# Attention with a projection, in one launch: V of a key tile moved ahead of P.V of pair 0, y in idle halves of other buffers, x loaded at once

## The chip, the core and the metric

The kernel runs on one core of one Trainium2 chip. The metric is the device time of one execution in microseconds (us). The median of three runs is compared; lower is better.

## The reference, cut to what matters

`x` is (4, 512, 64, 64) in fp32: 4 batches, 512 channels, N = 4096 positions. CI is 128.

```python
q = einsum('oc,bcn->bon', wq, x) + bq          # (4, 128, 4096); k and v in the same way
energy = einsum('bci,bcj->bij', q, k)          # 4096 x 4096 for each batch
attn = softmax(energy, axis=-1)
out = einsum('bcj,bij->bci', v, attn)
x1 = einsum('oc,bcn->bon', wo, out) + bo + x   # back to 512 channels, with the residual
# four blocks of 128 channels, each with its own 128x128 matrix wc[i]:
y = gelu(x1 + blockwise(x1, wc))               # (4, 512, 64, 64)
```

## The kernel before, in words

The queries are cut into 32 chunks of 512 positions (`QC`), 8 for each batch. There is one *period* g for each chunk. A period runs over 16 *pairs* p of key tiles (2 x 128 keys); a pass of that loop is called a slot here. In slot p TensorE computes the scores of pair p for the *next* chunk (`scores(p, g+1)`, below S(p)) and then P.V of pair p-1 for the present one (`values(p-1, g)`, below PV(p-1)). Most products are made of three fp32r matmuls of high and low parts (`split_product`, L479 to L481), so that each exponential is also needed as a high part and a rest.

The other engines follow pair by pair:

- ScalarE (ACT) copies the scores from PSUM to SBUF (`save`), takes the exponentials for the high parts (`exp_hi`: one instruction for both halves of an even pair, one for an odd pair) and once more into PSUM (`exp_whole`: tile 0 and 1 of an even pair, tile 2 of an odd one), and for the second half of odd pairs into `odd_nat`.
- VectorE (DVE) keeps the running maximum of the scores of the next chunk (`running_max(p)`, L1023 for p = 0, L1026 after), subtracts the high part from the exponential to get the rest (`rest_of_split`, L1041), and keeps the sum.
- GpSimd (POOL) subtracts the maximum of the present chunk from the saved scores, and keeps a second sum (`native_sum`).

PSUM holds the scores of two pairs (`s_ps`), so S(p) waits until `running_max(p-2)` is done (`max_done`). PV(p) waits for `rest_of_split` of its tiles (`p_lo_done`).

In the first 24 periods (g < 24, `project`) TensorE also makes V, K and Q of chunk n = g + 8. V takes four tiles k of 128 keys (`project_v`, L510, fp32), K and Q four channel parts each. V(0) stands at the head of slot 2, V(1) to V(3) after PV in slots 3 to 5, K and Q in slots 7 to 9 and 11 to 13. ACT splits x of chunk n part by part in slots 2 to 5 and saves V in slot 5 (`new_values`), and DVE makes the rest of V ahead of its slot 6 work (L1017).

At the end of a period come the four channel parts of y of the chunk before (`layer2(c)`, with Gelu on ACT into `y_buf[c]`), between them the transposes and broadcasts of the maximum and of the sum, and then PV(15). ACT ends with the last Gelu, loads the table of the exponential (a small exponential at L844), and begins the next period.

`x_raw` holds x of chunk n. Its parts 0 and 1 are also `y_buf[0]` and `y_buf[1]`, so x of the next chunk can be loaded into them only after y was stored. In periods 1 to 8 the second layer reads x unsplit (`raw=True`), which is loaded once more into `x_raw` in slot 10; later it reads the split x that was kept in DRAM.

All DMAs are issued by SyncE (SP) in one queue, in the order of the program. At the end of period g the order for g > 8 is: x parts 2 and 3; store of y 0; q of chunk g+2; store of y 1; x part 0; store of y 2; x part 1; store of y 3 (L345 is a store, L324 an x part, L264 and L265 q).

Of the kernel before, what the change touches and what calls it, by code (L numbers as in the profile page):

```python
# [5 lines left out]
def attention_conv_kernel(nc: bass.Bass, x: bass.AP, wq: bass.AP, bq: bass.AP, wk: bass.AP,  # L6
# [16 lines left out]
    P = 128  # L23
# [24 lines left out]
              for part in ("nat", "hi", "lo")]  # L48
    vn_dram = nc.dram_tensor("v_nat_scratch", [G, P, P], fp32, kind="Internal").ap()

    ctx = ExitStack()
    with ctx:
# [49 lines left out]
        y_buf = [x_raw[:, 0, :], x_raw[:, 1, :], stage_hi[:, :].bitcast(fp32), stage_lo[:, :].bitcast(fp32)]  # L102
# [7 lines left out]
        max_all = sb("max_all", [P, QC])  # L110
        sum_sb = sb("sum_sb", [P, QC])
# [46 lines left out]
        xs_spilled = sem("xs_spilled")  # L158
        m_split_hi = sem("m_split_hi")
# [48 lines left out]
        V_AT = 2  # L208
# [5 lines left out]
        Y_LOAD_AT = 10  # L214
# [22 lines left out]
        def _(sp):  # L237
# [76 lines left out]
            def load_xk_part(g, c):  # L314

                n = g + CHUNKS
                if c < 2:
                    sp.wait_ge(y_stored[c], 16 * (g - 1))
                elif g - 1 <= CHUNKS:
                    sp.wait_ge(y_ready, CT * (g - 2) + c + 1)  # L320
                else:
                    sp.wait_ge(vx_ready, n)
                    sp.wait_ge(xs_lo_done, CT * (n - 1) + c + 1)
                sp.dma_start(x_raw[:, c, :], x_part(n, c)).then_inc(xk_loaded[c], 16)  # L324

            def load_xk(g):

                n = g + CHUNKS
                for c in range(CT):
                    if g == 1:  # L330
                        sp.wait_ge(vx_ready, n)
                        sp.wait_ge(xs_lo_done, CT * (n - 1) + c + 1)
                    sp.dma_start(x_raw[:, c, :], x_part(n, c)).then_inc(xk_loaded[c], 16)

            def load_xy(m):

                for c in range(CT):
                    n = m + 1 + CHUNKS
                    sp.wait_ge(vx_ready, n + 1)
                    sp.wait_ge(xs_lo_done, CT * n + c + 1)  # L340
                    sp.dma_start(x_raw[:, c, :], x_part(m, c)).then_inc(xy_loaded[c], 16)
# [6 lines left out]
            def period(g):  # L348
# [4 lines left out]
                if g < 2:  # L353
                    load_xk(g)
                if t == 0 and g:
# [30 lines left out]
                following = 0 < g < G - CHUNKS - 1  # L386
                if following and g > CHUNKS:
                    load_xk_part(g + 1, 2)
                    load_xk_part(g + 1, 3)
                if g:  # L390
                    store(g - 1, 0, y_buf[0])
                if g + 2 < G:
                    load_q(g + 2)
                if g:
                    store(g - 1, 1, y_buf[1])
                if following:
                    load_xk_part(g + 1, 0)
                    if g <= CHUNKS:
                        load_xk_part(g + 1, 2)
                if g:  # L400
                    store(g - 1, 2, y_buf[2])
                if following:
                    load_xk_part(g + 1, 1)
                    if g <= CHUNKS:
                        load_xk_part(g + 1, 3)
                if g:
                    store(g - 1, 3, y_buf[3])
# [40 lines left out]
        def _(pe):  # L448
# [116 lines left out]
            def period(g, first=False, ahead=True, project=True, new_k=None, new_v=None, raw=False,  # L565
# [3 lines left out]
                for p in range(PAIRS):  # L569
                    if project and p == V_AT:  # L570
                        for c in range(CT):
                            pe.wait_ge(xk_loaded[c], 16 * (g + 1))
                        pe.wait_ge(q_lo_done, n)
                        if y:
                            pe.wait_ge(y_saved, START + CT * (g - 1))
                        project_v(0, x_raw, w_ps)
# [12 lines left out]
                    if p:  # L589
                        if p == 1 and y:  # L590
# [4 lines left out]
                    if project and V_AT < p < V_AT + PT:  # L595
                        project_v(p - V_AT, x_raw, w_ps)
# [126 lines left out]
        def _(act):  # L723
# [22 lines left out]
            def exp_hi(p, g, first, last=False):  # L746
# [20 lines left out]

            def exp_whole(p, g, first):
                for i, h in tiles(p):
                    if not first or i >= 2:  # L770
                        act.wait_ge(sums_done, TILES * g + i - 1)
                    elif i == 0:
# [393 lines left out]
```

## Time and profile before

| what | value |
|---|---|
| median of 3 runs | 2106.74 us (2106.42 to 2106.96) |
| the profiled execution: its own time, its span | 2107.38 us, 2105.6 us |
| mean granted clock of TensorE | 0.997 |
| periods 8, 10 and 25, from sum broadcast to sum broadcast | 63.90, 63.44, 56.72 us |
| busy share PE, DVE, ACT, POOL | 97%, 87%, 84%, 81% |

The periods are counted from the start of L562 on TensorE. Period 8 is one with raw x, period 10 one with split x, period 25 one without projections. Matmuls are pipelined: one of 512 columns is shown with about 0.39 us, while the next begins 0.23 us later. So a short wait does not show as idle time of TensorE; it is read from start to start.

### The profile page before, as it was taken

To read this page: it belongs to the slowest core of one execution; us is meant where nothing else is said; L and a number is where in the kernel's file an instruction comes from. 1 tells how busy PE (TensorE), PEld (TensorE's weight loads), DVE (VectorE), ACT (ScalarE), POOL (GpSimd) and SP (SyncE) were. 2 spreads that over 40 slices of the span, in tenths; PEclk is the share of its full clock that TensorE was granted. 3 is DMA by queue.
4 is the path that set the end of the run, shared out by engine and by line. 5 is a ranking of instruction groups with operands and counts; after the bars stand their busy time and mean duration, and the time that the engine had idled before them with its cause. 6 is when DMAs were issued, how large, how long until landed. Compare 5 with 4: busy or idle time off the path is not lost.

```text
span 2105.6 us, 31713 instructions
## 1 busy us (share of the span) xinstructions
PE 2048.8 (97%) x8908; PEld 1553.3 (74%) x8908; DVE 1827.8 (87%) x2397; ACT 1774.0 (84%) x2622; POOL 1711.1 (81%) x959
## 2 busy tenths in 40 slices
PE   8999999999999999999999999999999999999997
PEld 7877777777777777777777777777777776777764
DVE  3378889888888888888988898888898999999997
ACT  4477889888889888889888888888888888888886
POOL 3378888988889888889887789888889888888884
PEclk9999999999999999999999999999999999999999
DMA  5212332324553334443456432344454422222212
GB/s 185 81 56 93 130 138 88 120 77 150 197 192 107 111 117 150 158 145 106 145 184 204 159 126 99 102 158 149 163 171 160 152 70 70 70 70 70 70 42 98
DMA packets 130661, 259.51 MB, mean 123 GB/s; under 512 B 15024, under 2 KB 34480, under 8 KB 124208
## 3 DMA queue, kind: packets, MB, share of 16 engines
q1 hardware_dynamic: 130608, 258.80, 37.1%
q8 instruction: 34, 0.56, 0.1%
q14 instruction: 19, 0.16, 0.0%
HBM read 134.22 MB, written 124.52 MB: 123 GB/s over the span
## 4 chain that ended last, share of the span: by engine, by line
PE 71%; DVE 12%; issue 9%; ACT 5%; DMA 2%; POOL 1%; SPq 1%; ACTq 0%; DVEq 0%; POOLq 0%
PE s_ps L479 8%; PE s_ps L480 8%; PE s_ps L481 8%; PE pv_ps L530 7%; PE pv_ps L479 6%; PE pv_ps L480 6%; PE pv_ps L481 6%; DVE sum_sb L1049 4%; PE w_ps L510 4%; PE w_ps L479 3%; PE w_ps L481 3%; PE w_ps L480 3%; DVE max_sb L1026 3%; DVE even_lo L1041 3%; PE s_ps L552 1%
## 5 line engine op out<-in xcount | busy, mean ns | idle before, releaser
L928 POOL TENSOR_TENSOR s_sb<-s_sb,max_all 128x1024 f32<-128x1024 f32 x474 | 1136.0, 2418 | 0.0
L1026 DVE TENSOR_TENSOR max_sb<-s_ps,max_sb 128x1024 f32<-128x1024 f32 x480 | 583.1, 1215 | 36.7 <-ACT s_sb L744 30.2
L744 ACT ACTIVATE s_sb<-s_ps 128x1024 f32<-128x1024 f32 x512 | 526.2, 1028 | 91.0 <-PE s_ps L481 38.3
L1049 DVE TENSOR_TENSOR sum_sb<-p_ps,sum_sb 128x512 f32<-128x512 f32 x736 | 499.2, 678 | 0.0
L479 PE MATMUL s_ps<-q_hi,k_lo 128*128 128x512 f32 x1024 | 487.0, 476 | 10.2 <-DVE max_sb L1023 5.3
L775 ACT ACTIVATE p_ps<-s_sb 128x512 f32<-128x512 f32 x768 | 435.7, 592 | 1.7 <-DVE sum_sb L1049 1.7
L481 PE MATMUL s_ps<-q_hi,k_hi 128*128 128x512 f32 x1024 | 402.7, 393 | 0.0
L480 PE MATMUL s_ps<-q_lo,k_hi 128*128 128x512 f32 x1024 | 402.5, 393 | 0.0
L1041 DVE TENSOR_TENSOR even_lo<-p_ps,even_hi 128x512 fp32r<-128x512 f32 x512 | 348.7, 681 | 59.5 <-ACT p_ps L775 59.4
L914 POOL TENSOR_TENSOR rsum_all<-odd_nat,rsum_all 128x512 f32<-128x512 f32 x224 | 294.9, 1316 | 106.8 <-ACT odd_nat L779 106.8
L479 PEld LDWEIGHTS s_ps<-q_hi,k_lo 128*128 128x128 f32 x1024 | 192.6, 188 | 109.4 <-issue 36.2
L530 PE MATMUL pv_ps<-odd_nat,v_nat 128*128 128x512 f32 x512 | 262.1, 593 | 0.0
L764 ACT ACTIVATE even_hi<-s_sb 128x1024 fp32r<-128x1024 f32 x224 | 236.3, 1055 | 19.8 <-PE pv_ps L481 19.6
L925 POOL TENSOR_TENSOR s_sb<-s_sb,max_all 128x512 f32<-128x512 f32 x64 | 80.7, 1282 | 209.0 <-ACT max_all L789 209.0
L480 PEld LDWEIGHTS s_ps<-q_lo,k_hi 128*128 128x128 f32 x1024 | 192.9, 188 | 71.7 <-issue 41.3
L479 PE MATMUL pv_ps<-even_hi,v_lo 128*128 128x512 f32 x512 | 207.8, 406 | 21.9 <-DVE even_lo L1041 21.9
L481 PEld LDWEIGHTS s_ps<-q_hi,k_hi 128*128 128x128 f32 x1024 | 192.1, 188 | 43.1
L480 PE MATMUL pv_ps<-even_lo,v_hi 128*128 128x512 f32 x512 | 200.6, 392 | 0.0
L481 PE MATMUL pv_ps<-even_hi,v_hi 128*128 128x512 f32 x512 | 200.2, 391 | 0.0
L766 ACT ACTIVATE odd_hi<-s_sb 128x512 fp32r<-128x512 f32 x256 | 160.1, 625 | 30.7 <-POOL s_sb L928 15.9
L1041 DVE TENSOR_TENSOR odd_lo<-p_ps,odd_hi 128x512 fp32r<-128x512 f32 x256 | 173.6, 678 | 5.8 <-ACT p_ps L775 5.7
L779 ACT ACTIVATE odd_nat<-s_sb 128x512 f32<-128x512 f32 x256 | 158.7, 620 | 0.0
(175 smaller groups left out, 3191.7 us busy)
## 6 DMA issues: line engine op xcount, KB each, us to landing
x_raw<-in_x_dram SPq DMA_DIRECT2D x128, 256.0 KB, 5.4
xs_hi_scratch<-xs_hi SPq DMA_DIRECT2D x24, 1024.0 KB, 4.4
xs_lo_scratch<-xs_lo SPq DMA_DIRECT2D x24, 1024.0 KB, 7.2
xs_hi<-xs_hi_scratch SPq DMA_DIRECT2D x92, 256.0 KB, 4.9
xs_lo<-xs_lo_scratch SPq DMA_DIRECT2D x92, 256.0 KB, 5.8
out_dram<-x_raw SPq DMA_DIRECT2D x62, 256.0 KB, 3.5
q_hi_scratch<-stage_hi SPq DMA_DIRECT2D x31, 256.0 KB, 2.2
q_lo_scratch<-stage_lo SPq DMA_DIRECT2D x31, 256.0 KB, 2.6
```

The source lines that it names most:

```text
L479: pe.matmul(o, a_lo, b_hi, start=start, stop=False)
L480: pe.matmul(o, a_hi, b_lo, start=False, stop=False)
L481: return pe.matmul(o, a_hi, b_hi, start=False, stop=stop)
L530: mm = pe.matmul(pv_ps[:, :], v_nat[:, p // 2, :], odd_nat[:, p // 2 % 2, :], start=False, stop=(p == LAST))
L744: act.activation(s_sb[:, p, :, :], s_ps[:, p % 2, :, :], ACT.Copy).then_inc(s_saved, 1)
L764: act.activation(even_hi[:, :, :], s_sb[:, p, :, :], ACT.Exp)
L775: act.activation(p_ps[:, i % 2, :], s_sb[:, p, h, :], ACT.Exp).then_inc(exps_done, 1)
L914: pool.tensor_tensor(nat_sum[:, :], odd_nat[:, k % 2, :], nat_sum[:, :], ALU.add)\
L928: pool.tensor_tensor(s_sb[:, p, :, :], s_sb[:, p, :, :], max_all[:, None, :].broadcast_to([P, 2, QC]), ALU.subtract)\
L1026: dve.tensor_tensor(max_sb[:, :, :], s_ps[:, p % 2, :, :], max_sb[:, :, :], ALU.max)\
L1041: dve.tensor_tensor(lo, p_ps[:, i % 2, :], hi.bitcast(fp32), ALU.subtract)\
L1049: dve.tensor_tensor(sum_sb[:, :], p_ps[:, i % 2, :], sum_sb[:, :], ALU.add)\
```

## The change

- **V.** V(0) moves from the head of slot 2 to slot 1, between S(1) and PV(0). V(1) moves from slot 3 to the head of slot 2, V(2) and V(3) from slots 4 and 5 to slots 3 and 4.
- **y.** `y_buf[0]` becomes a half of `odd_nat`, `y_buf[1]` a half of `max_sb`. This adds waits: Gelu 0 waits for the native sum of the period, Gelu 1 for the folded maximum (`max_folded`), the exponential of pair 1 for the store of y 0, and `running_max(0)` for the store of y 1. In the last period the old places are used.
- **x.** All four parts of x of the next chunk are loaded together, ahead of the store of y 0 and so ahead of q in SP's queue. In periods 1 to 8 the second layer reads raw x from `xs_hi`, into which SP loads it in slots 12 to 14 from a copy in DRAM (`x0_dram`); SP makes that copy from x at the start of periods 0 to 7, DRAM to DRAM, 1 MB each.
- **Exponentials.** In pair 0 the exponential of tile 0 into PSUM comes ahead of the high part of the second half, and of the wait for that half's subtraction.

```diff
+    x0_dram = nc.dram_tensor("x0_scratch", [CHUNKS, P, CT, QC], fp32, kind="Internal").ap()
-        y_buf = [x_raw[:, 0, :], x_raw[:, 1, :], stage_hi[:, :].bitcast(fp32), stage_lo[:, :].bitcast(fp32)]
+        y_buf = [odd_nat[:, 0, :], max_sb[:, 1, :], stage_hi[:, :].bitcast(fp32), stage_lo[:, :].bitcast(fp32)]
+        y_buf_tail = [x_raw[:, 0, :], x_raw[:, 1, :], y_buf[2], y_buf[3]]
...
-        V_AT = 2
+        V_AHEAD_VALUES = (0,)
+        V_AHEAD_SCORES = (1,)
+        V_LATE = {3: (2,), 4: (3,)}
...
             def load_xs(m, c, project):
...
+                if m < CHUNKS:
+                    sp.wait_ge(x0_copied, 16 * (m + 1))
+                    sp.dma_start(xs_hi[:, c, :].bitcast(fp32), x0_dram[m, :, c, :]).then_inc(xy_loaded[c], 16)
+                    return
...
+            def load_xk(g):
                 n = g + CHUNKS
+                if g:
                     sp.wait_ge(vx_ready, n)
+                    sp.wait_ge(xs_lo_done, CT * n)
                 for c in range(CT):
                     sp.dma_start(x_raw[:, c, :], x_part(n, c)).then_inc(xk_loaded[c], 16)
...
-                if g < 2:
+                if g == 0:
                     load_xk(g)
+                if g < CHUNKS:
+                    sp.dma_start(x0_dram[g], x_v[:, 0, :, g * QC:(g + 1) * QC]).then_inc(x0_copied, 16)
...
-                    if 0 < g <= CHUNKS and p == Y_LOAD_AT:
-                        load_xy(g - 1)
-                    if g > CHUNKS and project and p in XS_IN_AT:
+                    if g and project and p in XS_IN_AT:
...
+                if g < G - CHUNKS - 1:
+                    load_xk(g + 1)
                 if g:
-                    store(g - 1, 0, y_buf[0])
+                    store(g - 1, 0, y_of[0])
                 if g + 2 < G:
                     load_q(g + 2)
...
             # TensorE, raw layer 2
-                    pe.matmul(to, M_nat[:, c, :], x_raw[:, c, :], start=True, stop=False)
+                    pe.matmul(to, M_nat[:, c, :], xs_hi[:, c, :].bitcast(fp32), start=True, stop=False)
             # TensorE, slot p
+                    if project and p == 2:
+                        for k in V_AHEAD_SCORES:
+                            project_v(k, x_raw, w_ps)
                     if ahead:
...
                         scores(p, g + 1)
                     if p:
+                        if project and p == 1:
+                            for c in range(CT):
+                                pe.wait_ge(xk_loaded[c], 16 * (g + 1))
...
+                            for k in V_AHEAD_VALUES:
+                                project_v(k, x_raw, w_ps)
...
                         values(p - 1, g)
+                    if project and p in V_LATE:
+                        for k in V_LATE[p]:
+                            project_v(k, x_raw, w_ps)
             # ScalarE, exp_hi of pair 0
                     act.activation(even_hi[:, 0, :], s_sb[:, 0, 0, :], ACT.Exp)
+                    exp_tile(0, 0, 0, g, first)
             # ScalarE, exp_whole
+                    if p == 1 and not first:
+                        act.wait_ge(y_stored[0], 16 * (g - 1))
             # ScalarE, end of a period
+                    act.wait_ge(natsum_done, CHUNKS * (g + 1) - 1)
                     for c in range(CT - 1):
+                        if c == 1:
+                            act.wait_ge(max_folded, g + 2)
             # VectorE, running_max
                 if p == 0:
+                    if y_of is not None:
+                        dve.wait_ge(y_stored[1], 16 * y_of)
```

## Rows read from the trace of the kernel before

**Rows 1.** The page, part 1: busy time, share of the span and instructions.

```profile
PE 2048.8 (97%) x8908; PEld 1553.3 (74%) x8908; DVE 1827.8 (87%) x2397; ACT 1774.0 (84%) x2622; POOL 1711.1 (81%) x959
```

**Rows 2.** Timeline of PE, slots 0 to 2 of period 11: start, duration, instruction.

```profile
820.79 0.79 PE L479 MATMUL s_ps<-q_hi,k_lo 128*128 128x512 f32 x1
...
823.73 0.39 PE L481 MATMUL s_ps<-q_hi,k_hi 128*128 128x512 f32 x1
824.36 0.50 PE L479 MATMUL pv_ps<-even_hi,v_lo 128*128 128x512 f32 x1 [0.24 <-DVE even_lo L1041]
...
827.28 0.50 PE L479 MATMUL s_ps<-q_hi,k_lo 128*128 128x512 f32 x1
```

**Rows 3.** Chain that ended last, slots 1 and 2 of period 10: start, us, what.

```profile
762.60 0.23 PE pv_ps L480
...
763.06 0.89 PE w_ps L510 x8
```

**Rows 4.** Timeline of ACT, end of period 10 and start of period 11.

```profile
819.84 0.69 ACT L785 ACTIVATE stage_lo<-w_ps,y_bias 128x512 f32<-128x512 f32 x1 [1.26 <-PE w_ps L481]
...
821.95 0.62 ACT L754 ACTIVATE even_hi<-s_sb 128x512 fp32r<-128x512 f32 x1
...
822.99 1.10 ACT L775 ACTIVATE p_ps<-s_sb 128x512 f32<-128x512 f32 x2
```

**Rows 5.** Windows, period 11: stretch, length, PE, PEld, DVE, ACT, POOL busy, PEclk, DMA, GB/s.

```profile
821.95:843.60 21.65, 21.20 (x104) 16.70 (x103) 18.81 (x26) 20.99 (x35) 21.65 (x12) 1.00 0.06 23
```

**Rows 6.** Timeline of DVE, slots 0 to 6 of period 11.

```profile
823.61 0.69 DVE L1041 TENSOR_TENSOR even_lo<-p_ps,even_hi 128x512 fp32r<-128x512 f32 x1 [0.91 <-ACT p_ps L775]
...
826.01 1.21 DVE L1023 COPY max_sb<-s_ps 128x1024 f32<-128x1024 f32 x1
...
843.69 0.56 DVE L1017 TENSOR_TENSOR stage_lo<-w_ps,stage_hi 128x384 fp32r<-128x384 f32 x1 [0.86 <-ACT stage_nat L740]
...
846.56 1.21 DVE L1026 TENSOR_TENSOR max_sb<-s_ps,max_sb 128x1024 f32<-128x1024 f32 x1
```

**Rows 7.** Timeline of PEld, the first weights of S(8) in period 11.

```profile
847.82 0.19 PEld L479 LDWEIGHTS s_ps<-q_hi,k_lo 128*128 128x128 f32 x1 [0.30 <-DVE max_sb L1026]
```

**Rows 8.** Timeline of PE, the first matmul of S(8) in periods 2 and 23.

```profile
273.73 0.50 PE L479 MATMUL s_ps<-q_hi,k_lo 128*128 128x512 f32 x1
...
1611.94 0.50 PE L479 MATMUL s_ps<-q_hi,k_lo 128*128 128x512 f32 x1
```

**Rows 9.** Timeline of SP's queue, end of period 10.

```profile
810.47 0.88 SPq L324 DMA_DIRECT2D x_raw<-in_x_dram  x2
814.47 0.34 SPq L345 DMA_DIRECT2D out_dram<-x_raw  x1
...
815.34 0.44 SPq L265 DMA_DIRECT2D q_lo<-q_lo_scratch  x1
```

**Rows 10.** DMA view, 804 to 824 us: bytes and rate; issues, KB each, us to landing.

```profile
DMA packets 2790, 5.09 MB, mean 254 GB/s; under 512 B 313, under 2 KB 313, under 8 KB 2789
...
x_raw<-in_x_dram SPq DMA_DIRECT2D x4, 256.0 KB, 4.8
...
q_lo<-q_lo_scratch SPq DMA_DIRECT2D x1, 256.0 KB, 4.5
```

**Rows 11.** Timeline of SP's queue and of PE, period 0.

```profile
118.19 1.94 SPq L333 DMA_DIRECT2D x_raw<-in_x_dram  x4
...
125.97 0.50 PE L479 MATMUL s_ps<-q_hi,k_lo 128*128 128x512 f32 x1
```

**Rows 12.** The tile x_raw, 118 to 126 us: its DMAs.

```profile
DMA to landing us min/median/max: 4.1/4.3/4.6
```

**Rows 13.** Timeline of PE, slots 0 to 2 of period 16.

```profile
1140.71 0.50 PE L479 MATMUL s_ps<-q_hi,k_lo 128*128 128x512 f32 x1 [1.25 <-DMA q_lo<-q_lo_scratch]
...
1146.20 1.13 PE L510 MATMUL w_ps<-wvT,x_raw 128*128 128x128 f32 x8 [1.12 <-issue]
```

**Rows 14.** Timeline of DVE, slot 2 of period 25, one without projections.

```profile
1714.23 0.69 DVE L1041 TENSOR_TENSOR even_lo<-p_ps,even_hi 128x512 fp32r<-128x512 f32 x1 [0.21 <-ACT p_ps L775]
```

More of the change, by code:

```diff
@@ L158, in attention_conv_kernel @@
         xs_spilled = sem("xs_spilled")
+        x0_copied = sem("x0_copied")
         m_split_hi = sem("m_split_hi")
@@ L207, in attention_conv_kernel @@
         LOADS2 = 2 + CT
-        V_AT = 2
+        V_AHEAD_VALUES = (0,)
+        V_AHEAD_SCORES = (1,)
+        V_LATE = {3: (2,), 4: (3,)}
+        XS_HI_AT = 2
         V_OUT_AT = 5
@@ L213, in attention_conv_kernel @@
         Q_OUT_AT = 13
-        Y_LOAD_AT = 10
         XS_OUT_AT = 9
@@ L385, in period @@
                     sp.dma_start(x_last_lo.bitcast(fp32), xs_dram[1][g]).then_inc(x_last_loaded, 16)
[L386 to L389, printed above, removed]
+                y_of = y_buf if g < G - 1 else y_buf_tail
+                if g < G - CHUNKS - 1:
+                    load_xk(g + 1)
                 if g:
-                    store(g - 1, 0, y_buf[0])
+                    store(g - 1, 0, y_of[0])
                 if g + 2 < G:
@@ L394, in period @@
                 if g:
[L395 to L407, printed above, removed]
+                    for c in range(1, CT):
+                        store(g - 1, c, y_of[c])
             def load_weights(i, w):
@@ L569, in period @@
                 for p in range(PAIRS):
[L570 to L576, printed above, removed]
+                    if project and p == 2:
+                        for k in V_AHEAD_SCORES:
+                            project_v(k, x_raw, w_ps)
                     if ahead:
@@ L589, in period @@
                     if p:
+                        if project and p == 1:
+                            for c in range(CT):
+                                pe.wait_ge(xk_loaded[c], 16 * (g + 1))
+                            pe.wait_ge(q_lo_done, n)
+                            if y:
+                                pe.wait_ge(y_saved, START + CT * (g - 1))
+                            for k in V_AHEAD_VALUES:
+                                project_v(k, x_raw, w_ps)
                         if p == 1 and y:
@@ L766, in exp_hi, with exp_tile @@
                     act.activation(odd_hi[:, :], s_sb[:, p, 0, :], ACT.Exp)
+            def exp_tile(p, i, h, g, first):
+                if not first or i >= 2:
+                    act.wait_ge(sums_done, TILES * g + i - 1)
+                elif i == 0:
+                    act.wait_ge(v_lo_done, CHUNKS)
+                    act.wait_ge(q_lo_done, CHUNKS)
+                act.activation(p_ps[:, i % 2, :], s_sb[:, p, h, :], ACT.Exp).then_inc(exps_done, 1)
             def exp_whole(p, g, first):
                 for i, h in tiles(p):
-                    if not first or i >= 2:
-                        act.wait_ge(sums_done, TILES * g + i - 1)
-                    elif i == 0:
-                        act.wait_ge(v_lo_done, CHUNKS)
-                        act.wait_ge(q_lo_done, CHUNKS)
-                    act.activation(p_ps[:, i % 2, :], s_sb[:, p, h, :], ACT.Exp).then_inc(exps_done, 1)
+                    if i:
+                        exp_tile(p, i, h, g, first)
                 if p % 2:
@@ L810, in period @@
                         split_a(g - 1)
-                    if project and V_AT <= p < V_AT + CT:
-                        c = p - V_AT
+                    if project and XS_HI_AT <= p < XS_HI_AT + CT:
+                        c = p - XS_HI_AT
                         act.wait_ge(xk_loaded[c], 16 * (g + 1))
@@ L833, in period @@
                     for c in range(CT):
-                        layer2(c, g - 1, y_buf[c], y2_ps[c], not project)
+                        layer2(c, g - 1, y_buf_tail[c], y2_ps[c], not project)
                     return
@@ L1018, in new_values, with running_max @@
                    .then_inc(v_lo_done, 1)
-            def running_max(p, m):
+            def running_max(p, m, y_of=None):
                 dve.wait_ge(s_saved, PAIRS * m + p + 1)
                 if p == 0:
+                    if y_of is not None:
+                        dve.wait_ge(y_stored[1], 16 * y_of)
                     dve.tensor_copy(max_sb[:, :, :], s_ps[:, 0, :, :]).then_inc(max_done, 1)
@@ L1087, in period @@
                     if p and ahead:
-                        running_max(p - 1, g + 1)
+                        running_max(p - 1, g + 1, None if first else g - 1)
                     if project and p - 1 == V_OUT_AT:
```

22 lines of the change are left out of this document (1 added, 21 removed).

## The prediction

> **What bounds the kernel now.** I read the page first, then the timeline of TensorE in one period, then those of the engines that feed it, and last the DMA queue. The page says TensorE: it is busy for 97% of the span [rows 1]. That invites one to look for its gaps and fill them. The gap that the change goes for is in slot 1. From the start of the last matmul of S(1) to the start of S(2) the timeline shows 823.73 to 827.28, or 3.55 us [rows 2]. The work in it is that matmul and the six of PV(0), 7 x 0.23, and one V tile, 0.89 [rows 3]: 2.50 us. So 1.05 us is lost there, and PV(0) is what waits, for the rest of the first exponentials on DVE [rows 2].
>
> The next question is who is late besides TensorE. ACT ends period 10 with the Gelu of y 3, which waited for TensorE until 819.84; then come the table load and, from 821.95, the exponentials [rows 4]. In the 21.65 us that follow, ACT is busy for 20.99 us in 35 instructions [rows 5], and the view of waits has no row for ACT in this stretch: it runs through from its start to the saving of V. DVE in turn waits for ACT's copy of V until 843.69, and from there runs through to the running maximum of pair 6, which starts at 846.56 and takes 1.21, so it ends at 847.77 [rows 6]. S(8) on TensorE needs just this maximum: its weights start at 847.82, after a wait of 0.30 that DVE's maximum ended [rows 7]. (The matmuls before it hide most of the 0.30.) A first matmul of S(8) that is shown with 0.50 in place of 0.39, the mark of such a wait, stands in 21 of the 24 periods with projections, the first in period 2 and the last in period 23 [rows 8].
>
> So there are two closed loops with almost the same length. One is TensorE alone, with its 1.05 us of stall in slot 1. The other is TensorE from S(8) to y 3, then Gelu, table load, ACT without a pause through six slots, DVE, and S(8) again. The stall at S(8) says that the second is at least as long as the first. A period becomes shorter only if both do.
>
> **The change part by part.**
>
> *V moved.* In period 11, S(1) would end at 823.73 + 0.23 = 823.96. V(0) takes 0.89 to 824.85, the six matmuls of PV(0) 1.39 to 826.24, V(1) to 827.13. DVE must have the two rests done by 824.85 and 825.55; it starts the first at 823.61 [rows 6] and the second, after a sum, about 1.3 us later (two instructions of up to 0.69), which ends at 825.6 and, with the first 0.52 earlier (below), at 825.1: in time. S(2) can start at 827.13 where it started at 827.28, and TensorE has done one V tile more: it is 0.15 + 0.89 = 1.04 us ahead. It keeps that lead through slots 3 to 7 and comes to S(8) 1.04 us sooner. There it meets 847.77, which depends on ACT's start and on ACT's own work, and neither has changed: the diff takes no instruction out of ACT's first six slots, and V is saved in slot 5 as before. I cost the gain at 0 per period; the stall goes from slot 1 to slot 8, where `running_max(6)` is late. The bounds are 0 and -1.04 us in each of the 21 periods.
>
> *Exponential of tile 0 first.* ACT does the two high parts from 821.95 to 822.99 [rows 4], 0.52 each, so tile 0 comes 0.52 us earlier. Tile 1, the copy of S(0) and all later ones come at the same time, for the same instructions are done in another order. DVE's first rest can start at 823.09, and `running_max(0)` at 825.5 instead of 826.01 [rows 6]. From pair 1 on DVE waits for ACT again. The gain is 0 beyond what V's row already has. In the 8 periods without projections DVE waits for ACT's tile in slot 2 by 0.21 us [rows 14], after which it is behind on its own; 0 there also.
>
> *y in other buffers.* The store of y 1 must land before `running_max(0)`. It is issued just after q, at about 815.8, and the DMAs here take 4 to 5 us [rows 10]; 821 is well before 825.5. The cover is 4 us; without it DVE's slot 1, with the rests behind it, would wait, and PV(1) for them. The wait for y 0 comes later still on ACT. Gelu 0's wait for the native sum and Gelu 1's for the folded maximum stand behind work that TensorE itself waits for at this place (it transposes the folded maximum in the same moment). 0, with 0.05 us for Gelu 1 as the bound.
>
> *x at once.* Before, two parts of x went ahead of q, at 810.47 [rows 9]; now four do: two more issues of 0.44, which fit before the store of 814.47, and 0.5 MB more. Over these 20 us the queue moved 254 GB/s [rows 10], so 0.52 MB takes 2.1 us if all of it stands in front of q, and nothing if it is gone by 814.47. q's low part is issued at 815.34 and lands 4.5 later, 819.84; S(0) starts at 820.79 [rows 2, 9, 10]. The margin is 0.95, so S(0) starts 0 to 1.15 us late. That would have hurt before; now TensorE has 1.04 + 0.05 to give until S(8), so I take 0, with 0.1 us per period as the upper bound. ACT's copy of S(0) has more room than that. In periods 1 to 8 four parts go ahead of q where none did, but half of the loads for y are gone; 0 as well. The DRAM copies start when the queue is empty (6% busy after 821.95 [rows 5]) and nothing waits for them until slot 12.
>
> The Trainium skill, in "DMA: Bandwidth & Descriptors", section "Queues, rings and completion order", says that each DMA engine takes the descriptors of one issuer's ring in order. By it, q really does queue behind all four x parts; the rows give only the landing times. It speaks against this part of the change, and it is the rival C below.
>
> *Period 0.* Here nothing covers x: the four loads are issued from 118.19 over 1.94 us [rows 11] and land after 4.1 to 4.6 [rows 12], the last at 119.65 + 4.6 = 124.2. V(0) now waits for that in slot 1, with PV(0) behind it: 124.2 + 0.89 + 1.39 + 0.89 = 127.4 for S(2), against 125.97, with 0.89 more done. Cost: 0.5 us.
>
> *Period 16.* After a batch's V was reloaded, S(0) waits 1.25 for q and V(0) 1.12 for x [rows 13]. The wait for x goes; q comes 0 to 2.1 later. Net -1.1 to +1.0; I take 0.
>
> **Sum.** 21 periods x 0, other steady ones 0, period 16 0, period 0 +0.5: +0.5 us. The profiled execution took 2107.38 (span 2105.6, 1.8 around it), 0.64 above the median of 2106.74. 2107.9 in its terms is 2107.2 as a median.
>
> **The rivals.**
>
> A. *TensorE is the bound, faster.* If S(8) doesn't hold it back, each of 21 periods gives 1.04: -22 us, 2086. For it: 97%, and the chain that ended last runs through TensorE in slots 1 and 2 [rows 1, 3]. Against it: the waits at S(8). The Trainium skill, in "Perfetto Trace Analysis", section "Identifying the Most-Contended Engine", takes the engine with the highest share first, and by that this is the result; the same section warns that the matmul's busy share is a poor measure. A weaker form: ACT's early slots gain half, from waits that the view doesn't show, -11 us, 2096. Chance 0.15 together.
>
> B. *A gain in one loop hidden by the other (my forecast).* 2107.2, from 2105 to 2111. Chance 0.67.
>
> C. *q lands too late, slower.* The place is S(0), the price begins where S(0) is over 1.1 us late, and from there each 0.1 us costs 0.1 us in up to 23 periods. At 1.5 us it is +9, 2117; with the copy of S(0) late as well, ACT's loop itself grows. For it: four x loads ahead of q in one queue, and period 16, where q already ended a wait. Against it: 0.95 of margin and 1.1 of new slack. Chance 0.18.
>
> D. *The stall is not filled, for V(0) waits for x in every period*, as in period 0. Four loads from 810.47 over 1.8 us and 4.8 us each land by 817, while V(0) comes at 823.96 [rows 9, 10]. It would need 7 us of delay; it is in C's chance.
>
> **How the numbers follow.** About 0.2% (4 us) is what a measurement of this kernel can tell from no change. B lies within it. Range: B whole (0.67), the nearer half of C and of A: 2099 to 2115. Faster 0.15, same 0.67, slower 0.18.
>
> **What would show it.** In the changed profile: PV(0) no longer waits in slot 1; S(2) follows V(1) at once; S(8) waits about 1.1 us for DVE's maximum of pair 6, in nearly all periods with projections; ACT still runs through from its first exponential to the saving of V, and the distance from there to S(8) is what it was; the period keeps its 63.4 and 63.9 us. S(0) may wait up to 1 us for q. Periods nearer 62.5 would show me wrong at S(8); S(0) waits above 1.1 us, or ACT waiting for `s_ps` in slot 0, would show C.

## The result, and the profile after

The changed kernel takes 2114.81 us (median of 7 runs, 2112.98 to 2115.50), the kernel before 2106.96 us on the same chip (7 runs, 2104.10 to 2108.88). The ratio is 1.0035, 95% interval 1.0024 to 1.0047: slower by 0.35%, about 7.4 us. That lies in the predicted range (2099 to 2115) by 0.2 us, but not in its likeliest part, "within 0.2%".

The profiled execution took 2114.16 us. From the page of the changed kernel, its parts 1, 4 and 5 (for part 5: count, then busy time and mean ns, then idle time before and what ended most of it):

```profile
span 2112.4 us, 31780 instructions
PE 2051.0 (97%) x8908; PEld 1552.9 (74%) x8908; DVE 1831.6 (87%) x2397; ACT 1775.5 (84%) x2622; POOL 1710.8 (81%) x959
PE 46%; ACT 20%; DVE 15%; issue 14%; DMA 2%; ACTq 1%; SPq 1%; POOL 1%; DVEq 0%; POOLq 0%
L457 PE MATMUL s_ps<-q_hi,k_lo 128*128 128x512 f32 x1024 | 480.0, 469 | 22.1 <-DMA q_lo<-q_lo_scratch 8.7
```

The busy times are those of before within 4 us [rows 1]. The last line has something new: DMAs of q end 8.7 us of waits of S(0). The chain that ended last now runs through ACT and DVE for more than a third (before: PE 71%, DVE 12%, ACT 5%).

To see where the time went, cut both traces at the broadcast of the sum (L562 before, L540 after), as the prediction's periods are; period 0 goes from the first broadcast of the maximum (116.72 before, 114.98 after) to the first of the sum. These are the starts on TensorE after, for broadcasts 0, 14, 15, 16, 22 and 23:

```profile
182.43 0.77 PE L540 MATMUL s_ps<-even_lo,ones_r 128*128 128x512 f32 x1
...
1073.70 0.48 PE L540 MATMUL s_ps<-even_lo,ones_r 128*128 128x512 f32 x1
...
1138.63 0.48 PE L540 MATMUL s_ps<-even_lo,ones_r 128*128 128x512 f32 x1
...
1205.35 0.48 PE L540 MATMUL s_ps<-even_lo,ones_r 128*128 128x512 f32 x1
...
1586.07 0.48 PE L540 MATMUL s_ps<-even_lo,ones_r 128*128 128x512 f32 x1
...
1651.85 0.48 PE L540 MATMUL s_ps<-even_lo,ones_r 128*128 128x512 f32 x1
```

| us | period 0 | 1 to 14, sum | 15 | 16 | 17 to 22, sum | 23 | a raw one (5) | a split one (20) | without projections (25) |
|---|---|---|---|---|---|---|---|---|---|
| before | 63.81 | 890.94 | 63.75 | 65.57 | 380.69 | 63.81 | 63.89 | 63.44 | 56.73 |
| after | 67.45 | 891.27 | 64.93 | 66.72 | 380.72 | 65.78 | 63.87 | 63.45 | 56.74 |
| difference | +3.64 | +0.33 | +1.18 | +1.15 | +0.03 | +1.97 | -0.02 | +0.01 | +0.01 |

The six stretches give +8.3 us. This execution's start, up to the first broadcast of the maximum, was 1.74 us shorter, and the end 0.2 longer: +6.8 us of span (2112.4 against 2105.6). So the steady periods are what they were, and nearly everything was lost in four: 0, 15, 16 and 23.

**A steady period.** Period 11 after, in the order PE, PEld, DVE, ACT (start, duration, instruction):

```profile
824.13 0.50 PE L457 MATMUL s_ps<-q_hi,k_lo 128*128 128x512 f32 x1 [0.73 <-DMA q_lo<-q_lo_scratch]
...
826.76 0.39 PE L459 MATMUL s_ps<-q_hi,k_hi 128*128 128x512 f32 x1
826.99 1.05 PE L488 MATMUL w_ps<-wvT,x_raw 128*128 128x128 f32 x8
827.80 0.48 PE L457 MATMUL pv_ps<-even_hi,v_lo 128*128 128x512 f32 x1
...
829.26 1.05 PE L488 MATMUL w_ps<-wvT,x_raw 128*128 128x128 f32 x8
830.06 0.48 PE L457 MATMUL s_ps<-q_hi,k_lo 128*128 128x512 f32 x1
```

```profile
849.91 0.19 PEld L457 LDWEIGHTS s_ps<-q_hi,k_lo 128*128 128x128 f32 x1 [0.51 <-DVE max_sb L1021]
```

```profile
827.54 1.21 DVE L1018 COPY max_sb<-s_ps 128x1024 f32<-128x1024 f32 x1
```

```profile
824.00 0.62 ACT L737 ACTIVATE even_hi<-s_sb 128x512 fp32r<-128x512 f32 x1
```

The stall in slot 1 is gone: V(0), PV(0), V(1) and S(2) stand back to back, and PV(0) waits for nothing [rows 2]. But count from ACT's first exponential, 821.95 before and 824.00 after. The weights of S(8) come 25.87 us behind it before [rows 7] and 25.91 after. They still wait for DVE's maximum of pair 6, now 0.51 us in place of 0.30. The windows row from ACT's first exponential to its saving of V, with the columns of [rows 5], shows why: 21.68 us with 35 instructions, 21.02 of them busy, against 21.65 and 20.99.

```profile
824.00:845.68 21.68, 21.55 (x106) 17.58 (x107) 18.86 (x25) 21.02 (x35) 21.68 (x13) 1.00 0.01 5
```

SP's queue and the DMA view at the end of period 10 show what q met:

```profile
812.34 3.63 SPq L331 DMA_DIRECT2D x_raw<-in_x_dram  x4
...
817.38 0.58 SPq L270 DMA_DIRECT2D q_lo<-q_lo_scratch  x1
```

```profile
x_raw<-in_x_dram SPq DMA_DIRECT2D x4, 256.0 KB, 8.0
...
q_lo<-q_lo_scratch SPq DMA_DIRECT2D x1, 256.0 KB, 6.7
```

q is issued at the same place of the period, but lands after 6.7 us in place of 4.5, and x after 8.0 in place of 4.8 [rows 10]. S(0) waits for it. By the last matmul of S(1), counted from ACT's first exponential, TensorE is 2.76 - 1.78 = 0.98 us late [rows 2, 4]. That eats nearly all the slack that the filled stall gave.

**Period 0.** PE, then SP's queue, and the landing of the four parts of x:

```profile
118.51 0.39 PE L459 MATMUL s_ps<-q_hi,k_hi 128*128 128x512 f32 x1
123.31 2.05 PE L488 MATMUL w_ps<-wvT,x_raw 128*128 128x128 f32 x8 [4.41 <-DMA x_raw<-in_x_dram]
...
128.72 0.48 PE L457 MATMUL s_ps<-q_hi,k_lo 128*128 128x512 f32 x1
```

```profile
116.45 1.94 SPq L331 DMA_DIRECT2D x_raw<-in_x_dram  x4
```

```profile
DMA to landing us min/median/max: 3.8/4.9/5.1
```

V(0) waits 4.41 us for x with PV(0) behind it, as predicted. Then the work between V(0) and S(2) takes 128.72 - 123.31 = 5.41 us, where 3.17 was reckoned.

**Periods 15, 16 and 23.** The first matmul of S(0) on PE in each:

```profile
1079.52 0.50 PE L457 MATMUL s_ps<-q_hi,k_lo 128*128 128x512 f32 x1 [1.44 <-DMA q_lo<-q_lo_scratch]
...
1144.64 0.50 PE L457 MATMUL s_ps<-q_hi,k_lo 128*128 128x512 f32 x1 [2.35 <-DMA q_lo<-q_lo_scratch]
...
1592.75 0.50 PE L457 MATMUL s_ps<-q_hi,k_lo 128*128 128x512 f32 x1 [1.49 <-DMA q_lo<-q_lo_scratch]
```

Before, S(0) waited for q in one period alone, 16, by 1.25 us [rows 13]; after, it does in 11 of the periods from 10 to 23, by 0.16 to 0.80 us in eight and by 1.44 to 2.35 in these three. In these three SP has just issued reloads of K (15 and 23) or V (16) when x and q come.

### The profile page after: what moved, and what is told of

It reads as the page before. It is cut to its first block, busy times and chain, and to the rows that moved or that the text cites. A ratio compares the mean times of both kernels' runs of the same rounds, so it can differ in the third digit from the quotient of the medians.

```text
span 2112.4 us, 31780 instructions
## 1 busy us (share of the span) xinstructions
PE 2051.0 (97%) x8908; PEld 1552.9 (74%) x8908; DVE 1831.6 (87%) x2397; ACT 1775.5 (84%) x2622; POOL 1710.8 (81%) x959
## 4 chain that ended last, share of the span: by engine, by line
PE 46%; ACT 20%; DVE 15%; issue 14%; DMA 2%; ACTq 1%; SPq 1%; POOL 1%; DVEq 0%; POOLq 0%
DVE sum_sb L1044 6%; ACT p_ps L758 5%; PE s_ps L457 5%; PE s_ps L458 5%; PE s_ps L459 5%; DVE max_sb L1021 4%; PE pv_ps L508 4%; PE pv_ps L457 3%; PE pv_ps L458 3%; PE pv_ps L459 3%; PE w_ps L457 3%; PE w_ps L459 3%; PE w_ps L458 3%; DVE even_lo L1036 3%; ACT xs_hi L710 3%
## 5 line engine op out<-in xcount | busy, mean ns | idle before, releaser
L457 PE MATMUL s_ps<-q_hi,k_lo 128*128 128x512 f32 x1024 | 480.0, 469 | 22.1 <-DMA q_lo<-q_lo_scratch 8.7
```

What stands on the lines that cost most here:

```text
L457: pe.matmul(o, a_lo, b_hi, start=start, stop=False)
```

## The experiments

All were timed against the kernel before on the same chip, in three groups: E1 to E4 (before: 2107.70 us, 33 runs), E5 to E8 (2107.42 us, 27 runs), E9 and E10 (2106.62 us, 9 runs). The first theory in the expectations is the account so far: moving V buys nothing because ACT's loop through DVE's maximum to S(8) is as long as TensorE's own, and the loss comes from x in period 0 and from q behind x where the queue is full.

| kernel | us | ratio to before, 95% | period 0 | 15 | 16 | 23 | raw (5) | split (20) |
|---|---|---|---|---|---|---|---|---|
| before | | | 63.81 | 63.75 | 65.57 | 63.81 | 63.89 | 63.44 |
| after | 2114.81 | 1.0035 (1.0024 to 1.0047) | 67.45 | 64.93 | 66.72 | 65.78 | 63.87 | 63.45 |
| E1 V(0) late in period 0 | 2109.85 | 1.0007 (0.9998 to 1.0016) | 63.12 | 66.82 | 65.65 | 64.56 | 63.87 | 63.44 |
| E2 q first | 2108.40 | 1.0002 (0.9993 to 1.0011) | 66.13 | 63.42 | 64.29 | 63.85 | 63.86 | 63.43 |
| E3 after, split later | 2106.80 | 0.9995 (0.9986 to 1.0004) | 66.96 | 65.55 | 66.53 | 65.52 | 63.36 | 63.14 |
| E4 before, split later | 2103.90 | 0.9980 (0.9971 to 0.9989) | 64.77 | 63.49 | 64.12 | 63.47 | 63.72 | 63.28 |
| E5 = E1 and E2 | 2103.41 | 0.9986 (0.9977 to 0.9995) | 62.87 | 64.14 | 63.45 | 63.48 | 63.89 | 63.44 |
| E6 = E5, split later | 2093.92 | 0.9931 (0.9918 to 0.9945) | 63.96 | 63.73 | 62.96 | 63.62 | 63.37 | 62.96 |
| E7 before, exponential only | 2105.30 | 0.9990 (0.9981 to 0.9999) | 62.90 | 63.45 | 64.94 | 63.44 | 63.88 | 63.46 |
| E8 after, V where it was | 2108.89 | 1.0009 (1.0000 to 1.0018) | 62.95 | 64.62 | 64.78 | 64.54 | 63.87 | 63.44 |
| E9 = E6, V where it was | 2094.75 | 0.9946 (0.9932 to 0.9959) | 61.97 | 63.18 | 63.02 | 63.02 | 63.46 | 63.04 |
| E10 = E4 and E7 | 2096.39 | 0.9945 (0.9931 to 0.9959) | 62.11 | 63.21 | 65.15 | 63.34 | 63.48 | 63.04 |

The medians are of 11 runs each (after 7, E6, E9 and E10 5); the periods are from each kernel's profiled execution.

**E1: in period 0 alone, V(0) at the head of slot 2 again.**

```diff
                     if project and p == 2:
+                        if first:
+                            for c in range(CT):
+                                pe.wait_ge(xk_loaded[c], 16 * (g + 1))
+                            pe.wait_ge(q_lo_done, n)
+                            for k in V_AHEAD_VALUES:
+                                project_v(k, x_raw, w_ps)
...
-                        if project and p == 1:
+                        if project and p == 1 and not first:
```

> The changed kernel, but in period 0 alone V(0) goes back to the head of slot 2, behind P.V of pair 0. Theory 1 (the loss of period 0 is V(0) waiting 4.4 us for x in front of P.V, and TensorE's clock falling meanwhile): the first sum broadcast comes 3 to 4 us sooner than in the changed kernel, TensorE does not fall to the lower clock at V(0), and the whole is 3 to 4 us shorter, ratio to the kernel before about 1.002. Rival (the DRAM copy that was put behind the loads of x is what costs): x still lands about 0.7 us later than before, and less than 1 us comes back.

Period 0 falls from 67.45 to 63.12, by 4.3 us, below that of before. On PE, PV(0) now goes ahead and the same loads, issued in the same order, cost V(0) half a microsecond:

```profile
124.82 2.02 PE L488 MATMUL w_ps<-wvT,x_raw 128*128 128x128 f32 x16 [0.54 <-DMA x_raw<-in_x_dram]
```

So the loss of period 0 is V(0)'s wait for x with PV(0) behind it, and the slow matmuls that followed (the granted clock is 1.00 here from 124.8 to 128.0 us). The x parts landed after 3.7 to 4.6 us here, with the copy to DRAM behind them as in the changed kernel; so that copy isn't what made the last of them 5.1 there.

**E2: q ahead of x in SP's queue.**

```diff
+                if g + 2 < G:
+                    load_q(g + 2)
                 if g < G - CHUNKS - 1:
                     load_xk(g + 1)
                 if g:
                     store(g - 1, 0, y_of[0])
-                if g + 2 < G:
-                    load_q(g + 2)
```

> The changed kernel, but q of chunk g+2 is loaded ahead of the four parts of x in SP's queue. Theory 1 (periods 15, 16 and 23 lost 1.2, 1.2 and 2.0 us because q landed behind x): the waits of S(0) for q go in these periods and the whole is 3 to 5 us shorter than the changed kernel; as q then lands even sooner than in the kernel before, up to 7. The other periods keep 63.45 and 63.87. Rival (these periods lose to the reloads of K or V, whatever the order of q and x): less than 1 us.

Periods 15, 16 and 23 fall by 1.5, 2.4 and 1.9 us against the changed kernel, to or below what they were before; no S(0) waits for q in them. In period 15 q now leaves ahead of x, and S(0) starts without a wait (SP's queue, then PE):

```profile
1068.80 0.43 SPq L270 DMA_DIRECT2D q_lo<-q_lo_scratch  x1
1069.33 3.62 SPq L331 DMA_DIRECT2D x_raw<-in_x_dram  x4
```

```profile
1077.37 0.79 PE L457 MATMUL s_ps<-q_hi,k_lo 128*128 128x512 f32 x1
```

Cut each of these periods once more, at ACT's first exponential (us from the sum broadcast to it + us from it to the next broadcast; a steady split period has 4.25 + 59.19):

| us | 15 | 16 | 23 |
|---|---|---|---|
| before | 4.59 + 59.16 | 4.85 + 60.72 | 4.59 + 59.22 |
| after | 4.97 + 59.96 | 4.25 + 62.47 | 5.78 + 60.00 |
| E2 | 4.24 + 59.18 | 5.11 + 59.18 | 4.67 + 59.18 |

The second part is the steady one in all three periods of E2, and in those of E5, which also has q first (59.17 to 59.20). For it the order of the queue is the cause. The first part is another matter. There y 3 waits for a part of the split x from DRAM: by 1.28 us in period 23 after, where 1.19 of the loss of 1.97 stands in this part, but also by 0.60 in period 16 of E2, 0.45 in period 15 of E5, and 0.33 in period 16 before. What makes it late isn't shown. Period 23 after (PE, ACT), then period 16 of E2 from ACT's first exponential to its end:

```profile
1588.06 0.49 PE L457 MATMUL w_ps<-xs_hi,M_two 128*128 128x512 f32 x1 [1.28 <-DMA xs_lo<-xs_lo_scratch]
...
1591.85 0.61 ACT L737 ACTIVATE even_hi<-s_sb 128x512 fp32r<-128x512 f32 x1
```

```profile
1142.81 0.62 ACT L737 ACTIVATE even_hi<-s_sb 128x512 fp32r<-128x512 f32 x1
...
1201.99 0.48 PE L540 MATMUL s_ps<-even_lo,ones_r 128*128 128x512 f32 x1
```

The steady periods stay at 63.86 and 63.43, though S(0) doesn't wait in them any more.

**E3 and E4: the split of x one slot later (slots 3 to 6), in the kernel after and in the kernel before.** ACT then has one split of 0.52 us less to do before it saves V; POOL's rests of x begin in slot 6 instead of slot 5. The two moves were not tried apart. In the changed kernel:

```diff
-        XS_HI_AT = 2
+        XS_HI_AT = 3
...
-        XS_AT = 5
+        XS_AT = 6
```

> The changed kernel, with the split of x on ACT one slot later (slots 3 to 6) and on GpSimd one slot later (6 to 9): one copy of 0.52 us less on ACT ahead of the exponentials of pair 6. Theory 1 (the loop over ACT's first six slots and S(8) sets the period): S(8) comes 0.5 us sooner, each of some 21 periods is 0.3 to 0.5 us shorter, the whole 6 to 11 us shorter than the changed kernel. Rival (TensorE alone sets the period, the wait at S(8) only takes up slack): no change, within 2 us.

In the kernel before, the same slots, with V left at `V_AT = 2`:

```diff
-                    if project and V_AT <= p < V_AT + CT:
-                        c = p - V_AT
+                    if project and XS_HI_AT <= p < XS_HI_AT + CT:
+                        c = p - XS_HI_AT
...
-        XS_AT = 5
+        XS_AT = 6
```

> The kernel before, with the same later split of x. Theory 1: TensorE's own loop, with its stall in slot 1, is only about 0.1 us shorter than ACT's, so each period gains at most 0.1 us, the whole 0 to 3 us against the kernel before; the stall of slot 1 stays and the wait at S(8) goes. Rival (ACT's loop alone sets the period of the kernel before, the stall in slot 1 has slack behind it): as much as in the changed kernel, 6 to 11 us.

These two tell the two loops apart. With the stall of slot 1 filled, the shorter ACT loop makes a raw period 0.51 us shorter (63.87 to 63.36). (In split periods it gives 0.1 to 0.5, for S(0) still waits for q there.) With the stall in place the same edit gives 0.17 (63.89 to 63.72), more than the 0.1 expected, and the whole 0.9980, about 4 us where 0 to 3 were expected. It is about what the wait at S(8) had cost: in period 11 S(8)'s second matmul comes 26.07 us after ACT's first exponential in place of 26.21. The weights of S(8) in period 11 of E3 still wait for DVE, 844.71 - 819.31 = 25.40 us after ACT's first exponential, 0.51 sooner than after; in E4 they come 846.93 - 821.32 = 25.61 behind it and wait for nothing. E3 and then E4, each with ACT's first exponential ahead:

```profile
819.31 0.62 ACT L737 ACTIVATE even_hi<-s_sb 128x512 fp32r<-128x512 f32 x1
...
844.71 0.19 PEld L457 LDWEIGHTS s_ps<-q_hi,k_lo 128*128 128x128 f32 x1 [0.51 <-DVE max_sb L1021]
```

```profile
821.32 0.62 ACT L755 ACTIVATE even_hi<-s_sb 128x512 fp32r<-128x512 f32 x1
...
846.93 0.19 PEld L480 LDWEIGHTS s_ps<-q_hi,k_lo 128*128 128x128 f32 x1
```

**E5: E1 and E2 together. E6: E5 with the split of E3.** Their edits are those above.

> The changed kernel with both repairs: V(0) behind P.V of pair 0 in period 0 alone, and q ahead of x in SP's queue. Theory 1 (the whole loss is those two places, and V's move gains nothing elsewhere because ACT's loop sets the period): period 0 about 63.1 us in place of 67, no wait of S(0) for q in periods 15, 16 and 23, all other periods as in the kernel before; the whole 2 to 3 us shorter than the kernel before, ratio 0.9985 to 0.9995. Rival (something of the change that is spread over all periods costs as well): not shorter than the kernel before.

> The repaired kernel, with the split of x one slot later on ACT and GpSimd. Theory 1: ACT's loop is 0.52 us shorter, TensorE has 1 us to give, so each of about 23 periods is 0.5 us shorter: 12 us less than the repaired kernel, some 14 to 15 less than the kernel before, ratio about 0.993; with the kernel before the same edit gave 0.15 us a period, for there TensorE's own loop ends it. Rival (q or x late again, or GpSimd becomes the bound): half of that.

E5 takes both losses back: 0.9986, a little faster than before, with steady periods of 63.89 and 63.44 as ever. E6 then takes about 0.5 us off nearly every period with projections and has the lowest time of all: 0.9931, 13.5 us below the kernel before by the medians. (Period 0 is 63.96 against 62.87 in E5: V(0) waited 0.94 us for x there, 0.31 in E5. E9 and E10, also with the later split, have 61.97 and 62.11.)

**E7: the kernel before with the exponential of tile 0 first, and nothing else.**

```diff
                     act.activation(even_hi[:, 0, :], s_sb[:, 0, 0, :], ACT.Exp)
+                    exp_tile(0, 0, 0, g, first)
```

> The kernel before, with nothing but the exponential of tile 0 of pair 0 moved ahead of the second half's high part. Theory 1: the stall of slot 1 gets about 0.5 us shorter and shows up at S(8), the period stays at 63.45 and 63.9; period 0 and the last periods may gain up to 0.5 us each; within 0.1% of the kernel before. Rival (the stall in slot 1 sets the period): 0.5 us in each of 24 periods, 12 us shorter.

Steady periods don't move (63.88, 63.46). Period 0 is 0.9 us shorter, and 15, 16 and 23 by 0.3 to 0.6; the timing, 0.9990, is at the edge of what can be told.

**E8: the changed kernel with V in its old slots.**

```diff
-        V_LATE = {3: (2,), 4: (3,)}
+        V_LATE = {3: (1,), 4: (2,), 5: (3,)}
...
                     if project and p == 2:
-                        for k in V_AHEAD_SCORES:
+                        for c in range(CT):
+                            pe.wait_ge(xk_loaded[c], 16 * (g + 1))
...
+                        for k in V_AHEAD_VALUES:
                             project_v(k, x_raw, w_ps)
```

> The changed kernel with V back in its old slots (V(0) at the head of slot 2, V(1) to V(3) after P.V in slots 3 to 5); y, x and the exponential stay changed. Theory 1 (V's move gives a steady period nothing but 1 us of slack before S(8), which hides late q): periods with raw x keep 63.87; periods with split x, where S(0) starts later, lose up to 0.5 us each; period 0 is near 63; 15, 16 and 23 lose 1 to 3 us each. The whole between 2 us shorter and 5 us longer than the changed kernel. Rival (V's move gains in the steady periods and the rest of the change takes it back): every period about 1 us longer than in the changed kernel, 20 us.

Steady periods: 63.87 and 63.44, the same again. So V's move adds nothing to them on top of the rest of the change. The whole is about 5.5 us shorter than the changed kernel (1.0009 against 1.0035), outside the 2 us shorter to 5 us longer expected: period 0 gives 4.5, and 15, 16 and 23 lose less, not more (64.62, 64.78, 64.54). S(0) waits for q in steady periods here too, and that costs nothing either. Period 12 of E8, the first matmuls of S(0) and of S(2), then ACT's first exponential:

```profile
884.43 0.50 PE L457 MATMUL s_ps<-q_hi,k_lo 128*128 128x512 f32 x1 [0.54 <-DMA q_lo<-q_lo_scratch]
...
889.47 0.48 PE L457 MATMUL s_ps<-q_hi,k_lo 128*128 128x512 f32 x1
```

```profile
884.49 0.62 ACT L734 ACTIVATE even_hi<-s_sb 128x512 fp32r<-128x512 f32 x1
```

With one V tile ahead of it, as before, S(2) comes 4.98 us after ACT's first exponential, where it came after 5.33 [rows 2, 4]: it is ahead in spite of the late S(0). That fits the exponential of tile 0, which is 0.52 sooner, and it raises a question: was it V's move at all that let E3 gain 0.51 where E4 gained 0.17? In E7, with the exponential alone, S(2) comes 828.40 - 823.60 = 4.80 us after it.

**E9 and E10: the later split, with the exponential first and V in its old slots.** E9 is E6 with the edit of E8; E10 is the kernel before with the edits of E4 and E7.

> E6 with V in its old slots in every period (the exponential of tile 0 first, q ahead of x and the later split stay). Theory V: it is V's move that fills TensorE's stall, so without it TensorE's own loop holds the period near what the later split gave in the kernel before: raw periods about 63.7, split ones about 63.3 us, 2100 to 2104 in all. Theory E: in E7 the exponential of tile 0 first already brought S(2) 0.53 us nearer to ACT's first exponential (4.80 in place of 5.33), as much as the later split can use; then raw periods are about 63.4, split ones about 62.9, and the whole is near E6's 2094.

> The kernel before with two edits: the exponential of tile 0 first, and the split of x one slot later. V, the buffers of y and the order of x and q as in the kernel before. Theory V: periods stay at about 63.7 (raw) and 63.3 (split), as with the later split alone, about 2103. Theory E: 63.4 and 62.9, 2093 to 2098, and S(8) still waits for DVE's maximum.

Theory V falls. Raw periods take 63.46 and 63.48 without V's move, 63.37 with it (E6), 63.72 with neither (E4). So in a raw period the later split alone gives 0.17, with the exponential first 0.41, with V moved as well 0.52: V's part is 0.1 us. In period 11 of E10 ACT's first exponential and the weights of S(8) lie 25.35 us apart, and S(8) waits no more, against the expectation, so TensorE's loop is the longer one there:

```profile
815.36 0.61 ACT L755 ACTIVATE even_hi<-s_sb 128x512 fp32r<-128x512 f32 x1
```

```profile
840.71 0.19 PEld L480 LDWEIGHTS s_ps<-q_hi,k_lo 128*128 128x128 f32 x1
```

Two small edits of the kernel before thus give 0.9945, hardly less than E6's 0.9931 (the intervals overlap).

## Why the prediction was right and wrong

**The whole: inside the range, but partly by luck.** The forecast was +0.5 us, and it came out 7 to 8 us slower. The range held because it took in half of rival C. What the prediction had right is the steady periods, mechanism and number; the loss stands in terms that it had put at 0 and at 0.5, and the number near rival C's 2117 came from three periods and period 0, not from the 23 periods that C priced.

**V moved, 0 per period: right.** S(8) stayed 25.9 us behind ACT's first exponential and the periods kept their length to 0.02 us. E8 (V back, no change) and E3 (ACT's loop 0.51 shorter, 0.51 gained) show the second loop. I took V's move for what fills TensorE's stall; E9 and E10 show that the exponential of tile 0 frees most of the slack, and that V's move is worth 0.1 us once ACT's loop is shorter. The share of TensorE in the page, 97%, says nothing of this. The Trainium skill, "Perfetto Trace Analysis", section "Identifying the Most-Contended Engine", has the engine of the highest occupancy optimized first, and says that the matmul's busy share is no good measure of TensorE's headroom. By that share TensorE came first here, and filling its gap gave nothing while the other loop was as long. Rival A fell.

**The stall at S(8), forecast at 1.1 us: 0.51.** In period 11 S(2) came 0.73 us later behind ACT's first exponential than before (6.06 against 5.33), with 0.89 of V more done: 0.16 ahead in place of 1.04, since S(0) and S(1) were late, S(1) by 0.98. That the lateness would be 0 to 1.15 was in the prediction; it came out near the top. But late q is not why the 1.1 didn't show. In period 5 S(0) was on time and S(2) came after 5.07 us (5.32 before), so that the lead was 1.14, and S(8) waited the same 0.51. The step that failed is that TensorE "keeps that lead through slots 3 to 7": it waited for DVE at S(3), S(6) and in PV(6) as well, and only the rest was left for S(8). These are the weights of PV(6)'s second tile and of S(8) in period 5 after:

```profile
465.75 0.19 PEld L457 LDWEIGHTS pv_ps<-even_hi,v_lo 128*128 128x128 f32 x1 [0.67 <-DVE even_lo L1036]
...
467.48 0.19 PEld L457 LDWEIGHTS s_ps<-q_hi,k_lo 128*128 128x128 f32 x1 [0.51 <-DVE max_sb L1021]
```

**Exponential first, 0 in steady periods: right** (E7), but only as long as ACT's loop holds: with the later split it is worth 0.24 (E10 against E4). `running_max(0)` starts 3.54 us after ACT's first exponential in place of 4.06, 0.52 sooner as reckoned, and nothing follows from it there. In period 0 it gives about 0.9 us, which the prediction did not count: PV(0) starts 5.09 us after the first broadcast of the maximum in E7, 6.33 before.

**y in other buffers, 0: right as far as the steady periods show;** it was not tried by itself. E9 has it, with x at once and q first, and E10 hasn't; their steady periods agree to 0.02 us.

**Period 0, +0.5: the term that was sized wrong.** It measured +3.64. The first broadcast of the maximum being zero, V(0) was to start 124.2 - 116.72 = 7.48 and S(2) 3.17 later. V(0) started at 123.31 - 114.98 = 8.33, 0.85 later: the last part of x took up to 5.1 us to land and not 4.6 [rows 12], and the remaining 0.3 lies mostly between its landing and V(0), which the prediction put at nothing. From there to S(2) it took 5.41, or 2.24 more, since the matmuls ran at the lower clock (below). 0.5 + 0.85 + 2.24 = 3.6. The step that failed is the use of full-speed durations (0.89, 1.39, 0.89) behind a wait of over 4 us. E1 removed the wait and took 4.3 us back. (E2 and E3 load x in period 0 in the same way; there V(0) waited 3.94 and 3.75 us, and the period took 66.13 and 66.96.)

**x at once, 0, and period 16, 0: wrong in three periods.** These two terms were to be 0; 15, 16 and 23 cost 1.18, 1.15 and 1.97, of which 0.80, 1.75 and 0.78 stand behind ACT's first exponential, where E2 shows q to be the cause (1.6 of the 1.75 are slow matmuls behind the wait, see below). Rival C named the mechanism and the point (S(0) more than 1.1 us late). It came out at about 1.24: S(0) was 2.01 and 2.06 us late in 15 and 23, which cost 0.77 and 0.81 over a steady period, and 1.29 late in 11, which cost 0.06. But the prediction priced it for all periods alike and weighed only the steady margin, from period 11. Of the three, it weighed only 16, with its reload of V; the reloads of K ahead of 15 and 23 fill the queue just as well. In 16 the wait for x at V(0) did go, as foreseen [rows 13], and ACT's copy of S(0) then waited for TensorE, as rival C said of the case where ACT's own loop grows. On ACT, period 16:

```profile
1147.08 1.02 ACT L727 ACTIVATE s_sb<-s_ps 128x1024 f32<-128x1024 f32 x1 [2.06 <-PE s_ps L459]
```

By the Trainium skill, "DMA: Bandwidth & Descriptors", section "Queues, rings and completion order", each DMA engine takes one issuer's descriptors in order; q behind four x parts, landing after 6.7 us in place of 4.5, and E2's recovery agree with it.

**"That would have hurt before": not borne out.** The prediction held that a late S(0) needs the slack that V's move makes. In E8 V is back, S(0) waits 0.54 us, and nothing is lost: PV(0) waited for the rests on DVE before [rows 2], and the lateness goes into that wait. Only what goes past it counts, in 15, 16 and 23. (E8 has the exponential of tile 0 first as well, but the rows of before say the same: without the wait S(2) could have started at 823.96 + 1.39 + 0.89 = 826.24, and it started at 827.28.) Where q is later still, V's move makes it dearer. In 15 and 23 S(0) starts 0.81 and 0.98 us behind ACT's first exponential in E8, 0.85 and 0.90 after; from that exponential to the sum broadcast it takes 59.53 and 59.67 in E8, 59.96 and 60.00 after. After, S(2) has one V tile more ahead of it and comes about 0.9 us later; that this is the way it acts was not tested.

**Open:** periods 15, 16 and 23 differ by 1 to 2 us between kernels that treat them alike (15: 64.93 after, 66.82 in E1, 65.55 in E3). Two things vary in the traces: the wait of y 3 for the split x (in period 15 0.46 us after, 0.34 in E1, 1.19 in E3), and whether TensorE's clock falls behind the wait for q (it did in period 15 of E1). Each profile is one execution, and the runs don't tell what sets either. The sums hold for the whole all the same: from after to E5 the four periods give 10.9 us, and the ratios 1.0035 and 0.9986 about 10.3.

## What to carry to other kernels

Before filling a stall on the busiest engine, look for the next place where that engine waits, and follow what it waits for back round the period: where a second loop is as long, edits to both together pay more than the sum of each (the later split 0.17 us a period, the exponential 0, both 0.41). Then try each edit of the bundle with the second loop relieved: here the largest one, V's move, was the least needed. When a transfer is moved ahead of another in a queue, check it not in a steady period but where the queue is fullest, at reloads and at the start. Work that needs a first load belongs behind work that doesn't, at least in the first period.

## What was not expected of the hardware

TensorE's clock fell behind some waits and not behind others as long. The windows rows (columns as in [rows 5], the granted clock third from the end) of period 0 after, from V(0) on, and of period 16 after around S(0); then of period 16 of E8 around S(0), and of period 0 of E4 from PV(0) on:

```profile
123.30:125.50 2.20, 2.19 (x9) 2.19 (x10) 1.85 (x3) 1.13 (x2) 2.20 (x2) 0.50 0.71 277
125.60:127.70 2.10, 2.10 (x6) 1.64 (x5) 0.16 (x1) 0.00 (x0) 2.10 (x2) 0.50 0.00 0
...
1144.60:1148.00 3.40, 3.36 (x9) 2.69 (x10) 1.90 (x4) 1.34 (x2) 3.40 (x3) 0.60 0.46 163
```

```profile
1141.10:1144.50 3.40, 3.34 (x14) 2.74 (x15) 2.40 (x5) 2.08 (x4) 3.40 (x3) 1.00 0.51 182
...
122.90:126.70 3.80, 3.78 (x13) 3.13 (x14) 3.80 (x6) 3.72 (x6) 3.80 (x3) 0.55 0.04 16
```

Behind 4.41 us without work the granted clock is 0.50, the lower level of 1.2 GHz, and matmuls of 512 columns follow each other every 0.43 us in place of 0.23 until about 127.7. In period 16, behind 2.35 us, S(0) begins at 0.23 and then goes at 0.43 until 1148.5; these two lines of PE are 0.43 apart:

```profile
1145.56 0.63 PE L457 MATMUL s_ps<-q_hi,k_lo 128*128 128x512 f32 x1
1145.99 0.63 PE L458 MATMUL s_ps<-q_lo,k_hi 128*128 128x512 f32 x1
```

In period 15, behind 1.44 us, S(0) kept 0.23. But the length of the wait alone doesn't decide it. In period 16 of E8 S(0) waited 2.35 us too, in that of E1 2.87, and the granted clock stayed at 1.00. In period 0 PV(0) waited 2.42 us before and 2.44 in E4, with the same instructions up to there: the clock stayed at 1.00 before and was 0.55 in E4, and that is the 0.96 us by which E4's period 0 is longer. What decides it isn't shown. Where the clock fell it cost 2.2 us in period 0 after, and 1.4 to 1.6 us in period 16 after, 15 of E1 and 16 of E3, where it took 7.4 to 7.5 us from S(0) to S(2) in place of 5.95.

The start also varies: the first broadcast of the maximum came between 114.85 us (E3) and 119.43 us (E7) in the twelve profiles, which is more than most differences told here; only medians of runs, and period lengths, are compared for that reason.
